# A state-space mixer as one straight stream of steps, with part of its inputs made on GpSimd

## What was changed

The loop over batch entries is unrolled: each engine goes straight through 64 units, 2048 steps, and a pass's end and the next one's beginning are spread over steps as the other preparation is. The norm ahead of an entry is made in unit 5 of the entry before, into a tile of its own; the final norms and merges are made in the last unit and in the next entry's first. In steps 9, 11, 13, 15, 21 and 23 of each 32, GpSimd makes the input (into SBUF, two steps ahead), and ScalarE puts the decay into the PSUM slot in place of the copy of B's row. C's rows have three buffers where they had four; B's rows are asked for two steps ahead where it was one. VectorE's other work now stands between the input and the scan of a step, where most of it stood behind the scan.

```diff
         scratch_scope()
         UNITS = 2 * LAYERS
-        SUBS = UNITS * HALVES
-        STEPS = SUBS * STATE
+        PER_UNIT = HALVES * STATE
+        ALL_UNITS = B * UNITS
+        STEPS = ALL_UNITS * PER_UNIT
         PAD = TAPS - 1
         BUFS = 3
         B_BUFS = 3
-        C_BUFS = 4
+        C_BUFS = 3
         DECAY_BUFS = 4
         DECAY_LEAD = 3
-        POOL_STEPS = ()
+        POOL_STEPS = (9, 11, 13, 15, 21, 23)
         POOL_LEAD = 2
         SUM_LAG = 2
         BC = 32
...
+        T_TURN = T_NORM + 2
+        T_FIN = T_Z - 1
+        HEAD_UNIT = 5
...
+        def other_norm(n):
+
+            i, at = divmod(n, UNITS)
+            if at == UNITS - 1:
+                return ("final", i, 0)
+            if at == 0 and i > 0:
+                return ("final", i - 1, 1)
+            if at == HEAD_UNIT and i + 1 < B:
+                return ("head", i + 1, 0)
+            return None
...
+            def load_b(q):
+
+                n, t = divmod(q, PER_UNIT)
+                s = t % STATE
+                if t == 0:
+                    sp.wait_ge(rows_stored, 16 * (n + 1))
+                last = q - B_BUFS
+                if last >= 0 and on_pool[last]:
+                    sp.wait_ge(pool_input_ready, pool_index[last] + 1)
+                if last >= 0 and not on_pool[last]:
+                    sp.wait_ge(b_copied, vector_index[last] + 1)
+                last = -1
+                if last >= 0:
+                    sp.wait_ge(b_copied, last + 1)
+                sp.dma_start(b_all[:, q % B_BUFS, :], bc_rows[n % 2, s:s + 1, :].to_broadcast([P, T])).then_inc(b_loaded[q % B_BUFS], 16)
+
+            def load_c(q):
+
+                n, t = divmod(q, PER_UNIT)
+                row = STATE + t % STATE
+                if q >= C_BUFS:
+                    sp.wait_ge(multiplied, q - C_BUFS + 1)
+                sp.dma_start(c_all[:, q % C_BUFS, :], bc_rows[n % 2, row:row + 1, :].to_broadcast([P, T])).then_inc(c_loaded[q % C_BUFS], 16)
...
+            for q in range(STEPS):
+                n, t = divmod(q, PER_UNIT)
+                if n + 1 < ALL_UNITS and t == T_XPROJ + 4:
+                    store_rows(n + 1)
+                if q + 2 < STEPS:
+                    load_b(q + 2)
+                load_c(q)
...
+            norm_scale(("head", 0, 0))
+            norm_scale(("unit", 0, 0))
+            for k in range(2):
+                soft_sum(0, 0, k)
+            for q in range(STEPS):
+                n, t = divmod(q, PER_UNIT)
+                if t == T_NORM and n + 1 < ALL_UNITS:
+                    norm_scale(("unit", n + 1, 0))
+                if t == T_FIN + 1 and other_norm(n) is not None:
+                    norm_scale(other_norm(n))
+                if q + POOL_LEAD < STEPS and on_pool[q + POOL_LEAD]:
+                    input_of(q + POOL_LEAD)
+                multiply(q)
+                for m, h, k in soft_steps(n, t):
+                    if k in (5, 6):
+                        soft_sum(m, h, k - 5)
+            norm_scale(("final", B - 1, 1))
...
+            def update(n, g):
+
+                i, at = divmod(n, UNITS)
+                if at < 2 and i > 0 and g == 0:
+                    dve.wait_ge(hn_ready, norm_place["final", i - 1, at] + 1)
+                dve.wait_ge(work_ready, place["out", n, g] + 1)
+                tiles = slice(4 * g, 4 * g + 4)
+                nc.vector.tensor_tensor(res[:, n % 2, tiles, :], residual("unit", n, 0)[:, tiles, :],
+                                        work("out", n, g).rearrange("p (j c) -> p j c", c=C), ALU.add).then_inc(read_of("out", n, g), 1)
+
+            def merged(who, g):
+
+                dve.wait_ge(work_ready, place["merge", who, g] + 1)
+                half = x[:, who[0] * TILES + 4 * g:who[0] * TILES + 4 * g + 4, :]
+                if who[1] == 1:
+                    dve.wait_ge(*read_mark("merge", (who[0], 0), g))
+                nc.vector.tensor_tensor(half, half, work("merge", who, g).rearrange("p (j c) -> p j c", c=C),
+                                        ALU.add).then_inc(read_of("merge", who, g), 1)
...
+            norm_stats(("head", 0, 0))
+            norm_moments(("head", 0, 0))
+            norm_stats(("unit", 0, 0))
+            norm_moments(("unit", 0, 0))
+            for h in range(HALVES):
+                for k in range(TAPS):
+                    convolve(0, h, k)
+            soft_lost(0, 0)
+            step_input(0, 0)
+            for q in range(STEPS):
+                n, t = divmod(q, PER_UNIT)
+                more = n + 1 < ALL_UNITS
+                other = other_norm(n)
+                state_input(q)
+                if more and t == T_NORM:
+                    norm_moments(("unit", n + 1, 0))
+                if n >= 1 and t in (T_UPDATE, T_UPDATE + 1):
+                    update(n - 1, t - T_UPDATE)
+                if more and T_CONV <= t < T_CONV + HALVES * TAPS:
+                    convolve(n + 1, *divmod(t - T_CONV, TAPS))
+                if other is not None and t == T_FIN + 1:
+                    norm_moments(other)
+                if other is not None and other[0] == "final" and t in (T_FIN + 7, T_FIN + 8):
+                    merged(other[1:], t - T_FIN - 7)
+                for m, h, k in soft_steps(n, t):
+                    if k == 4:
+                        soft_lost(m, h)
+                    if k == 8:
+                        step_input(m, h)
+                scan(q)
+                if t % STATE == SUM_LAG and q >= STATE:
+                    gate(q // STATE - 1)
+                if more and t == T_UPDATE + 1:
+                    norm_stats(("unit", n + 1, 0))
+                if other is not None and t == T_FIN:
+                    norm_stats(other)
```

More of the change, by code:

```diff
@@ L1094, in mamba_sync @@
         def mamba_sync(sp):
[L1095 to L1148, removed]
@@ L1150, in macaron_kernel @@
+            for q in range(STEPS):
[5 more added lines that the diff above has]
+                load_c(q)
+                if n >= 1 and n + 1 < ALL_UNITS and t == T_UPDATE + 4:
+                    sp.wait_ge(work_ready, place["out", n - 1, 1] + 1)
+                    load(n + 1)
         LOADS = 5 * 16
@@ new lines, in piece, with turn @@
+            def piece(*name):
+                if place[name] > 1:
+                    pe.wait_ge(read_of(*name), place[name] // 2)
+            def turn(kind, n, g, norm):
+                if g == 0:
+                    pe.wait_ge(hn_ready, norm_place[norm] + 1)
+                piece(kind, n, g)
+                for j in range(4):
+                    last = nc.tensor.transpose(work(kind, n, g)[:, j * P:(j + 1) * P], xn[:, 4 * g + j, :], ident[:, :])
+                last.then_inc(work_ready, 1)
@@ new lines, in in_proj, with x_proj @@
+            def in_proj(n, kind, k):
+                h, g = divmod(k, 2)
+                pe.wait_ge(m_weights[n % 2], LOADS * (n // 2 + 1))
+                piece(kind, n, k)
+                at = DIN * (kind == "z") + h * P
+                nc.tensor.matmul(work(kind, n, k), w_in[:, n % 2, at:at + P], hnT[:, cols[g]], start=True, stop=True).then_inc(work_ready, 1)
+            def x_proj(n, g):
+                pe.wait_ge(u_ready, 2 * n + 2)
+                piece("x", n, g)
+                for h in range(HALVES):
+                    last = nc.tensor.matmul(work("x", n, g)[0:XP, :], w_xp[:, n % 2, h, :], u[:, 2 * (n % 2) + h, cols[g]], start=(h == 0), stop=(h == 1))
+                last.then_inc(work_ready, 1)
@@ new lines, in dt_proj, with out_proj @@
+            def dt_proj(n, k):
+                h, g = divmod(k, 2)
+                piece("dt", n, k)
+                nc.tensor.matmul(work("dt", n, k), w_dt[:, n % 2, h * P:(h + 1) * P], proj[0:RANK, cols[g]], start=True,
+                                 stop=True).then_inc(work_ready, 1)
+            def out_proj(n, g):
+                pe.wait_ge(gated, 2 * n + 2)
+                piece("out", n, g)
+                for j in range(4):
+                    t = 4 * g + j
+                    for h in range(HALVES):
+                        last = nc.tensor.matmul(work("out", n, g)[:, j * C:(j + 1) * C], sz[:, (2 * n + h) % 4, t * P:(t + 1) * P],
+                                                w_out[:, n % 2, h, :], start=(h == 0), stop=(h == 1))
+                last.then_inc(work_ready, 1)
@@ new lines, in merge @@
+            def merge(who, g):
+                piece("merge", who, g)
+                d = who[1]
+                for j in range(4):
+                    at = slice((4 * g + j) * P, (4 * g + j + 1) * P)
+                    into = work("merge", who, g)[:, j * C:(j + 1) * C]
+                    last = nc.tensor.matmul(into, hnT[:, at], merge_w[:, d, :], start=True, stop=(d == 1))
+                    if d == 0:
+                        last = nc.tensor.matmul(into, m_ones[:, :], merge_b[:, :], start=False, stop=True)
+                last.then_inc(work_ready, 1)
@@ new lines, in make @@
+            def make(kind, n, k):
```

(199 more changed lines are left out.)

619 lines of the change are left out of this document (178 added, 441 removed).

## The program it belongs to

```python
def _mamba(x, inW, cw, cb, xpW, dtW, dtb, Alog, Dp, outW):
    xz = x @ inW.T
    u, z = jnp.split(xz, 2, axis=-1)
    uc = jnp.transpose(u, (0, 2, 1))
    uc = jax.lax.conv_general_dilated(uc, cw[:, None, :], (1,), [(K - 1, 0)], ..., feature_group_count=DIN)
    u = jax.nn.silu(jnp.transpose(uc, (0, 2, 1)) + cb)
    xdbl = u @ xpW.T
    dtr, Bm, Cm = jnp.split(xdbl, [R, R + S], axis=-1)
    dt = jax.nn.softplus(dtr @ dtW.T + dtb)
    A = -jnp.exp(Alog)
    def step(h, inp):                      # DIN = 256 channels, S = 16 states
        dt_t, B_t, C_t, u_t = inp
        dA = jnp.exp(dt_t[..., None] * A)
        dBu = (dt_t * u_t)[..., None] * B_t[:, None, :]
        h = dA * h + dBu
        y = jnp.einsum('bds,bs->bd', h, C_t)
        return (h, y)
    ...
    y = jnp.moveaxis(ys, 0, 1) + u * Dp
    y = y * jax.nn.silu(z)
    return y @ outW.T
```

## Baseline

| what | value |
|---|---|
| time, median of 3 | 13038.64 us (13038.32 to 13040.72) |
| the profiled execution: time / span | 13039.82 us / 13038.0 us |
| VectorE (DVE) busy | 10124.8 us, 78% of the span |
| ScalarE (ACT) busy | 7557.0 us, 58% |
| GpSimd (POOL) busy | 5966.5 us, 46% |
| TensorE matmul (PE) busy | 9056.4 us, 69% |
| DMA, steps' stretch 2640 to 11960 us | 0.70 of 16 engines, 235 GB/s |
| VectorE busy in that stretch | 8421.84 us of 9320 |

### Profiler output for the unedited kernel

One profiled execution on the slowest core, in us unless ns is written; L12 is line 12 of the kernel. 1 busy time (PEld: TensorE's weight loads), 2 busy tenths in 40 slices (PEclk: granted clock), 3 DMA queues, 4 the chain that ended last, 5 costly groups with the idle time before them and its releaser, 6 DMA issues.

```text
span 13038.0 us, 112660 instructions
## 1 busy us (share of the span) xinstructions
PE 9056.4 (69%) x27707; PEld 4462.9 (34%) x27707; DVE 10124.8 (78%) x11257; ACT 7557.0 (58%) x9079; POOL 5966.5 (46%) x2639
## 2 busy tenths in 40 slices
PE   4434599967756775676666677667756766776999
PEld 3323477722222222222222222222222222223776
DVE  7767822279979997998999799889979997996222
ACT  1222233367757776775777577667767766775433
POOL 0000000046656665665666566656656665664000
PEclk7666699988888888888888888888888888888999
DMA  1000000057757776775777577767757775774000
GB/s 31 0 0 0 0 0 0 0 183 250 252 195 247 253 248 199 248 253 197 250 246 255 195 250 244 233 220 251 244 202 250 252 252 192 250 254 165 0 0 13
DMA packets 679552, 2208.61 MB, mean 169 GB/s; under 512 B 105081, under 2 KB 140090, under 8 KB 679018
## 3 DMA queue, kind: packets, MB, share of 16 engines
q1 hardware_dynamic: 679018, 2203.03, 50.3%
HBM read 2190.16 MB, written 12.58 MB: 169 GB/s over the span
## 4 chain that ended last, share of the span: by engine, by line
issue 49%; DVE 20%; PE 20%; ACT 7%; POOL 3%; DVEq 1%; ACTq 0%; DMA 0%; POOLq 0%; SPq 0%
DVE psum L1598 11%; PE psum L1240 6%; PE psum L840 4%; PE psum L830 4%; DVE arena L1572 3%; PE psum L1238 2%; ACT arena L1357 2%; DVE arena L1616 2%; ACT psum L1369 2%; PE psum L1186 1%; DVE arena L1530 1%; DVE arena L1587 1%; POOL arena L1459 1%; PE psum L1201 1%; DVE arena L1581 1%
## 5 line engine op out<-in xcount | busy, mean ns | idle before, releaser
L1459 POOL TENSOR_TENSOR arena<-arena 128x1024 f32<-128x1024 f32 x2048 | 5250.0, 2565 | 2770.3 <-DVE arena L1616 2378.1
L1240 PE MATMUL psum<-arena,ident 128*128 128x512 f32 x8192 | 4647.4, 691 | 1775.2 <-POOL arena L1459 1774.4
L1616 DVE TENSOR_TENSOR_SCAN arena<-arena,psum 128x1024 f32<-128x1024 f32 x2048 | 4680.5, 2285 | 261.8
L1369 ACT ACTIVATE psum<-arena 128x1024 f32<-128x1024 f32 x2048 | 2094.7, 1023 | 2043.2 <-DVE arena L1616 2038.4
L1240 PEld LDWEIGHTS psum<-arena,ident 128*128 128x128 f32 x8192 | 1582.7, 211 | 4457.9 <-POOL arena L1459 2907.5
L1598 DVE TENSOR_TENSOR psum<-arena,psum 128x1024 f32<-128x1024 f32 x2048 | 2486.2, 1214 | 180.6 <-ACT psum L1369 155.2
L1357 ACT ACTIVATE arena<-arena,m_col 128x1024 f32<-128x1024 f32 x2048 | 2322.4, 1138 | 17.3 <-POOL arena L1494 15.2
L1476 POOL TENSOR_TENSOR arena<-arena,minus_one 128x8 f32<-128x8 f32 x80 | 16.3, 204 | 2916.6 <-DVE arena L1554 2916.6
L884 ACT ACTIVATE arena<-psum,b 128x512 f32<-128x512 f32 x1024 | 700.5, 687 | 1110.7 <-PE psum L830 1108.3
L792 DVE SCALAR_TENSOR_TENSOR arena<-psum,route,arena 128x128 f32<-128x128 f32 x1024 | 286.7, 344 | 1153.6 <-PE psum L840 1146.0
L1238 PE MATMUL psum<-arena 128*128 128x512 f32 x512 | 403.7, 882 | 934.0 <-DVE arena L1530 905.0
(11 more groups left out here) (193 smaller groups left out, 8381.5 us busy)
## 6 DMA issues: line engine op xcount, KB each, us to landing
arena<-bc_rows SPq DMA_DIRECT2D x4096, 512.0 KB, 4.9
arena<-in_L_attn_fw_in_W_dram SPq DMA_DIRECT2D x32, 256.0 KB
arena<-in_L_attn_bw_in_W_dram SPq DMA_DIRECT2D x32, 256.0 KB
bc_rows<-arena SPq DMA_DIRECT2D x64, 128.0 KB, 2.0
x<-in_L_attn_x_dram SPq DMA_DIRECT2D x8, 512.0 KB, 7.3
arena<-in_L_ffn_w_dram SPq DMA_DIRECT2D x2, 2048.0 KB, 9.7
arena<-in_L_attn_fw_out_W_dram SPq DMA_DIRECT2D x32, 128.0 KB
arena<-in_L_attn_bw_out_W_dram SPq DMA_DIRECT2D x32, 128.0 KB
```

The source lines that it names most:

```text
L1240: last = nc.tensor.matmul(y_bank[:, cols[g]], ident[:, :], prod[:, q % BUFS, cols[g]], start=False, stop=(s == STATE - 1))
L1369: act.activation(slot_bank[q % 2], b_all[:, q % B_BUFS, :], ACT.Copy).then_inc(b_copied, 1)
L1459: pool.tensor_tensor(prod[:, q % BUFS, :], state[:, q % BUFS, :], c_all[:, q % C_BUFS, :], ALU.mult).then_inc(multiplied, 1)
L1616: nc.vector.tensor_tensor_scan(state[:, q % BUFS, along], decay[:, along], driven[:, along], 0.0, ALU.mult, ALU.add).then_inc(scanned, 1)
```

## Forecast, written ahead of the run

VectorE was taken to bound the mixer's steps. Savings of 425 us (seams), 515 us (input multiplies) and some 80 us (waits), together 1,020, less 130 us given back, took 13,039 to 12,150 us, range 11,980 to 12,420.

## On the chip

New time over old: 1.034, so slower.

| kernel | time, us | ratio to before |
|---|---|---|
| before | 13039.27 (13038.32 to 13040.72) | 1 |
| changed | 13482.97 (13482.74 to 13484.16) | 1.034 (1.0328 to 1.0352) |

The change makes the kernel 444 us slower. The forecast was 12,150 us.

What follows compares the result with a forecast made beforehand.

Steps and rivals of the forecast that it cites:

- VectorE bounds the steps: Mixer's steps: VectorE is the limit, busy 571 of 600 us without a seam, against GpSimd 414 and ScalarE 431.
- The seams: Between passes: 86 us from last scan to next first input, VectorE working some 25; removing seven saves 425 us.
- hides some 80 us of 0.13 us waits: Between input and scan on VectorE: other work standing there hides about ten 0.13 us waits per unit, some 80 us.
- 384 input multiplies saved: Six steps in each unit: VectorE loses the input multiply and its wait, 1.34 us each, 515 us together.
- 130 us given back: GpSimd's extra multiplies (0.84 busy) and late C rows with three buffers: estimated cost 2 us per unit, 130 us.
- The other side: GpSimd, C's row loads waiting behind it, paces the stream: VectorE stalls 18 us more per unit, about 13,150 us; slower: 0.03.

## Afterwards

### Why the prediction was wrong

The main cause: on VectorE the change moved the preparation work (update, convolution, softplus, dt*u) from behind the scan to between a step's input multiply and its scan. There its instructions with two SBUF inputs start about 1 us after GpSimd's multiply and wait for its end (a convolution tap took 2.53 us where it took 1.26), and what they need from TensorE, ScalarE and GpSimd is asked for before it is ready. Moving this work back, and nothing else, took the changed kernel from 13,483 to 12,840 us, faster than before; making the same move in the kernel before (softplus and dt*u also one step later, as in the change) took that from 13,040 to 13,879 us. The time can be followed from kernel to kernel. From the third row on each is one edit away from the row above; the first step is the straight stream together with the third buffer for C's rows instead of a fourth and the earlier loads of B's rows, which were not run apart:

| kernel | us | step |
|---|---|---|
| before | 13,040 | |
| straight stream, scan first, no GpSimd steps, next unit's transposes at the old step | 12,741 | -299 |
| the same with the transposes and what follows one step earlier | 12,967 | +226 |
| preparation between input and scan | 13,924 | +957 |
| six GpSimd steps: the changed kernel | 13,483 | -441 |

The fastest kernel measured is the second row, with neither the new order nor GpSimd steps nor the earlier transposes. Scan first with the six GpSimd steps and the transposes at their old step was not run.

- *VectorE bounds the steps.* Right for the kernel before (571 of 600 us busy), and the reason why it hurt: GpSimd could take its waits out of 2,770 us of idle time, VectorE had next to none.
- *The seams are worth 7 x (86 - 25) = 425 us.* Right in mechanism, too high in size. From the end of a pass's last scan to the next pass's first input VectorE was busy 28.58 us of 85.65, not 25 (the row below), which makes seven seams 400 us. The stream brought 299 us when the transposes kept their step. The waits of the residual update (102 us against 26.5 before) and dt*u (236 us busy against 190) are 122 us more than before, about the size of what is missing.

```profile
core 0: us, PE busy (x) PEld busy (x) DVE busy (x) ACT busy (x) POOL busy (x), PEclk, DMA share, GB/s
3790.22:3875.87 85.65, 36.84 (x105) 17.60 (x103) 28.58 (x84) 36.18 (x52) 11.15 (x11) 0.68 0.14 44
```

- *The next unit's transposes, and all that hangs on them, one step earlier.* The prediction put this at nothing; it did not speak of it. The x projection then followed the step in which TensorE stands at the gate, VectorE's wait for the slot went from 135 to 421 us, and three quarters of the stream's gain were gone.
- *VectorE's other work between input and scan hides some 80 us of 0.13 us waits and costs nothing.* This is the step that failed. The hidden part is real: VectorE's idle time ahead of the plain scans is 211 us with the scan first and 126 us in the changed kernel, 86 us less. But in the changed kernel the same move made the taps (+186 us, the first of each half +28), dt*u (+191) and softplus's rest (+86) longer and added waits (dt*u 153, update 115, first tap 42): 801 us of busy time and waits, less the 86, against 643 of time (busy times of neighbours overlap a little). Two figures of the kernel before gave it away: GpSimd's multiply at a mean of 2.565 us against 2.36 undisturbed, and its 3.31 us beside a tap of 1.26. The prediction used the 2.565 us as the multiply's price, left the taps at their old length, and did not ask which of the two engines was waiting or what decides it.
- *384 input multiplies saved at 1.34 us: 515 us.* Mis-sized. With the scan first the six steps brought 128 us: against the same kernel without them the waits for the slot rose by 97 us, those of the first tap for u by 150, and the convolution's busy time by 149. These 396 us, taken from 515, leave 119, near the 128. In the changed order they brought 441 us, as they also shelter three taps of a unit; their taps are 213 us shorter in all.
- *130 us given back by GpSimd's queue, 0.84 busy, and by C's rows.* The wrong place. GpSimd was busy 417 of 600 us, 0.70. Its inputs are made two steps ahead, in steps 7, 9, 11, 13, 19 and 21, so two of the six and not four lie among the taps of steps 10 to 17. In the changed kernel GpSimd waited 15.9 us in 49 waits for a row, against 3.5 before, and stood idle 2,895 us ahead of its multiplies. That leaves the third buffer of C no room to cost much; it was not put back alone, so its price is read, not run.
- *The other side: GpSimd paces the stream and stalls VectorE by 18 us more per unit, 13,150 us.* The side was right to name, the mechanism was not: GpSimd was not too full, it only was first. The sum was off as well: 64 units of 18 us are 1,152 us, which on top of 12,150 gives 13,300.

### What to carry to other kernels

Where VectorE and GpSimd both work from SBUF and one of them bounds the kernel, put the bounding engine's instructions with two SBUF inputs right behind the instruction that releases the other engine, so that they start first. Work on PSUM belongs behind them: one PSUM multiply of 1.2 us in between was enough to let GpSimd start first. A multiply that lasts 2.36 us in most steps and 3.31 in some is likely waiting for somebody already: find out for whom before moving either. Work shifted by a step in one engine's list has to be checked against where each other engine stands in that step, as a gate or a table load there can return all that a removed seam gave.

### What the runs showed of the hardware

- A convolution tap on VectorE (two SBUF tensors and a column) and a GpSimd multiply of SBUF tensors took nearly as long together as one behind the other in the rows shown. From the first start to the last end the pair took 3.48 us with VectorE first (1.26 beside 3.31) and 3.44 with GpSimd first (2.53 beside 2.35), where 1.26 and 2.36 are 3.62; the second one paid. The scan (one of decay and input in SBUF, the other in PSUM) and the multiply on the PSUM slot kept means of 2.26 to 2.29 and 1.21 us in all kernels, GpSimd busy or not. So did the norm's statistics, which read one SBUF tensor: a mean of 278 ns in the kernel before and 276 in the changed one. GpSimd's multiply beside eight of them has its undisturbed length:

```profile
5035.84 1.62 DVE L1583 BATCH_NORM_STATS2 stats<-arena 128x6 f32<-128x128 f32 x8
5035.89 2.36 POOL L1493 TENSOR_TENSOR ffn_w<-arena 128x1024 f32<-128x1024 f32 x1
```

- The first tap, a multiply of one SBUF tensor by a column, gets longer too: 731 ns in the kernel before, 729 in the straight stream with scan first and no GpSimd steps, 1,464 in the kernel before with the new order alone, 1,653 in the changed kernel. The Trainium skill, page "SBUF — State Buffer", section "Who interferes with whom", lists such an instruction among those that can run in a mode that takes both port pairs; the trace agrees in that it, too, waits.
- Unrolling the 8 passes added no wait for instructions that shows on VectorE: the straight stream with scan first, no GpSimd steps and the transposes at their old step, 12,741 us, has no idle time put down to issue there. GpSimd has 311.3 us so put down ahead of its multiplies, where the kernel before has none; what they are was not looked into, and they are part of 2,796 us that it stood idle there.
